# Values projected behind pairs 3 and 4, selection copies between key loads, and zero products ahead of three pairs, in an attention block on eight cores

## The chip, the cores and the metric

The kernel runs on one Trainium2 chip, the same program on all 8 cores, each with its own batch row of 512 tokens. The metric is the device time of one execution in microseconds (us), that of the slowest core. A core has five engines that run side by side: TensorE (PE), VectorE (DVE), ScalarE (ACT), GpSimd (POOL), and SyncE (SP), which here only issues transfers. They wait for each other by semaphores. Each engine works through its own list of instructions in order, and a transfer (DMA) that ACT or SP issues stands in that same list.

## What is computed

Each core computes, for x of 512 tokens by 128 features:

```python
xn = _layernorm(x, axis=-1)
# attention: 16 heads of 8, with a relative position term
q, k, v = proj(Wq, bq), proj(Wk, bk), proj(Wv, bv)
attn = jnp.einsum('bhld,bhrd->bhlr', q, k) * scale
dist = jnp.clip(arange(L)[None, :] - arange(L)[:, None], -64, 8) + 64
rel = jnp.einsum('bhld,lrd->bhlr', q, dist_emb[dist]) * scale
attn = jax.nn.softmax(attn + rel, axis=-1)
out = einsum('bhlr,bhrd->bhld', attn, v) -> [B, L, H];  out @ Wo.T + bo
# feed-forward: 64 scalars, each widened to 16 and summed back
s = jnp.einsum('btd,dm->btm', xn, Win) + bin_
h = jax.nn.relu(s[..., None] * W1 + b1)
g = jnp.einsum('btmh,mh->btm', h, W2) + b2
x + attention + (g @ Wout + bout)
```

## The kernel before

**Stages.** After loading and layer norm, PE projects q and k. ACT and DVE write them as a 16-bit high part and a 16-bit low part. Then the main loop runs over steps k = 0 to 42. Its pieces are:

- *Maximum of pair k* (k = 0 to 31). For 16 queries and all 16 heads PE computes the scores against all 512 keys into two PSUM banks (the "base" product with `kh`, line 400, then the relative term with `toep`, line 418). DVE reduces each bank to a row maximum in `mcol` (line 732, two reductions a pair). The banks come from a ring of four, later three. PE may write a bank only when DVE has read its former content (`a_free`).
- *Row c*, after pairs 4, 8, 12 and so on: PE turns the maxima of one 64-query chunk (line 503), DVE casts them to `mrow` (line 652), and SP writes them by two small transfers into `qbd` (line 313), where they are subtracted as part of the product.
- *Exponential of unit i* at step k = i + 7. A unit is one chunk of 64 queries against 128 keys. PE multiplies `kst` by `qbd` (lines 453 and 465) and, for keys near the diagonal, adds the relative term (line 478). ACT takes the exponential (line 821). Unit 0 may start only when all of `kst` and `qbd` has landed (`d_kst`, `d_qbd`), row 0 has landed (`d_m0`), and the values are copied (`c_v`).
- *Values* (line 492), four steps of every eight, from k = 12.

**Around the change.** At k = 0 and 1 PE chooses low parts of q (`select`), which ends in `b_sel`. ACT then copies the four selected banks to `bqc` (line 784). At k = 2 and 3, after the maximum products, PE projects the values of two token tiles each (line 637) into the first of those four banks. At k = 2 it waits for the first copy of line 784, since it overwrites that bank. ACT copies the result to `vrow` (line 789) and computes ten of the sixteen MLP activations (line 792), the other six between exponentials. POOL spreads q into `bd` (line 269) and the copies `bqc` into `bq3` (line 276), chunk after chunk in the order 0, 2, 1, 3, 4 and so on. Pair 8 and unit 4 wait for the sets of chunks 2 and 1.

ACT's list issues four key loads (`load_keys`, line 264, on `kst`) between `b_sel` and its copies. SP's list issues eight loads of the high part of q (`load_diagonal`, line 259), then the write of the low part (line 295), two key loads, and four loads of the low part, which wait for that write to land.

`keep_busy(n, bank)` multiplies zeros by zeros, n products of 128x512. The kernel before has them only at its start; line 542 is this helper's.

Of the kernel before, what the change touches and what calls it, by code (L numbers as in the profile page):

```python
# [16 lines left out]
NH, D = 16, 8  # L17
# [4 lines left out]
LT = L // P  # L22
# [42 lines left out]
TA = TL + P  # L65
# [69 lines left out]
PLAN, _ = ring_plan()  # L135
# [16 lines left out]
def build(nc, x, early, late, toep_raw, out):  # L152
# [3 lines left out]
    with ExitStack() as ctx:  # L156
# [44 lines left out]
        vrow = sb("vrow", [P, LT, NH, VW])  # L201
# [13 lines left out]
        ps_b, ps_o = ps[:, B0:B0 + 4], ps[:, O_BANK]  # L215
# [25 lines left out]
        NQDMA = 12  # L241
        NG = 10

        RELU0 = 10

        def out_cols(i):

# [6 lines left out]
        def load_diagonal(eng, a, x):  # L254

            for g in range(2):
                for r in range(2):
                    row = 64 * g + 2 * D * a + D * r
                    eng.dma_start(qbd[row:row + D, :, r], q_d[x][g, :, r].rearrange("s d q -> d s q")).then_inc(d_qbd, 16)
# [18 lines left out]
        with nc.Block() as block:  # L278
            @block.sync
            def _(sp):  # L280
                for n, d_x in ((0, d_x0), (2, d_x1)):
                    sp.dma_start(base[:, n:n + 2], x[n * P:(n + 2) * P].rearrange("(t p) f -> p t f", p=P)).then_inc(d_x, 16)

                sp.wait_ge(d_x1, 16)
                sp.dma_start(traw[:], toep_raw).then_inc(d_toep, 16)
                sp.dma_start(lw[:], late).then_inc(d_late, 16)

                sp.wait_ge(c_qn, 1)
                sp.dma_start(q_d[0].rearrange("g s r d q -> (g s r d) q"), qnh[:]).then_inc(d_q[0], 16)
                sp.wait_ge(d_q[0], 16)  # L290
                sp.wait_ge(c_qbd0, 1)
                load_diagonal(sp, 0, 0)
                load_diagonal(sp, 1, 0)
                sp.wait_ge(c_qnl, 1)
                sp.dma_start(q_d[1].rearrange("g s r d q -> (g s r d) q"), qnl[:]).then_inc(d_q[1], 16)
                sp.wait_ge(d_k[1], 16)
                sp.wait_ge(c_kst0, 1)
                load_keys(sp, 1, 1, 0, TA, d_kst)
                sp.wait_ge(d_q[1], 16)
                load_diagonal(sp, 2, 1)  # L300
                for c in range(NCH):
                    if c == 1:

                        sp.wait_ge(d_k2[0], 16)
                        load_keys(sp, 0, 0, TA, TW, d_kst2)
                        load_keys(sp, 2, 0, TA, TW, d_kst2)
                        sp.wait_ge(d_k2[1], 16)
                        load_keys(sp, 1, 1, TA, TW, d_kst2)
                    sp.wait_ge(w_free, c + 1)
                    for u in range(2):  # L310
                        dst = bass.AP(qbd, MROW * 8 * L + CH * c + 2 * GQ * u, [[64 * 8 * L, 2], [L, HG], [1, 2 * GQ]])
                        src = bass.AP(mrow, (u * 2 + c % 2) * 2 * P, [[2 * 4 * P, 2], [2 * GQ, HG], [1, 2 * GQ]])
                        sp.dma_start(dst, src).then_inc(d_m[c % 2], 16)
                for n in range(LT):
                    sp.wait_ge(o_ev, 3 * max(n, 2) + 3)
                    sp.dma_start(out[n * P:(n + 1) * P], base[:, n]).then_inc(d_out, 16)
                sp.wait_ge(d_out, 16 * LT)
# [58 lines left out]
            def _(pe):  # L376
# [211 lines left out]
                for k in range(NSTEP):  # L588
                    if k == 1:
                        pe.wait_ge(c_s, 1)  # L590
                    if k == 2:
                        pe.wait_ge(c_kl, 3)
                    i = k - AHEAD
                    if i == 0:

# [30 lines left out]
                    if k < 2:  # L626
# [3 lines left out]
                        m = select(1, range(HG * k, HG * k + HG))  # L630
                        if k == 1:
                            m.then_inc(b_sel, 1)
                    if k in (2, 3):
                        if k == 2:
                            pe.wait_ge(c_bqc, 1)
                        for n in (2 * k - 4, 2 * k - 3):
                            m = nc.tensor.matmul(ps_b[:, 0, n * P:(n + 1) * P], xT[:, n * P:(n + 1) * P], lw[:, L_WV:L_WV + H],  # L637
                                                 start=(n == 0), stop=True, skip_group_check=True)
                        if k == 3:
                            m.then_inc(v_full, 1)  # L640
                    for step, what, n in EVENTS:
                        if step == k:
# [101 lines left out]
            def _(act):  # L744
# [33 lines left out]
                act.wait_ge(d_k[0], 16)  # L778
                act.wait_ge(c_kst0, 1)
                load_keys(act, 0, 0, 0, TA, d_kst)  # L780
                load_keys(act, 2, 0, 0, TA, d_kst)
                act.wait_ge(b_sel, 1)
                for n in range(4):
                    nc.scalar.copy(bqc[:, 4 * n:4 * n + 4].rearrange("p h b -> p (h b)"), ps_b[:, n]).then_inc(c_bqc, 1)
                act.dma_start(k_d[0].rearrange("g s r k -> (g s r) k")[:, TA:TW], kh[:, KT0 + TA:KW]).then_inc(d_k2[0], 16)
                act.wait_ge(c_kl, 3)
                act.dma_start(k_d[1].rearrange("g s r k -> (g s r) k")[:, TA:TW], kl[:, TA:TW]).then_inc(d_k2[1], 16)
                act.wait_ge(v_full, 1)
                nc.scalar.copy(vrow[:, :, :, 0:D], ps_b[:, 0].rearrange("p (n h d) -> p n h d", n=LT, h=NH)).then_inc(c_v, 1)

                def mlp_relu(k):
                    nc.scalar.activation(relu[:, k], s_in[:], ACT.Relu, bias=lw[:, L_B1 + k:L_B1 + k + 1],  # L792
# [1 line left out]

                act.wait_ge(c_s, 1)
                act.wait_ge(d_late, 16)
                for k in range(RELU0):
                    mlp_relu(k)

                def take_sums(lt):  # L800
# [72 lines left out]
```

## Time and profile before

| | before |
|---|---|
| time, median of 2 runs | 92.63 us (92.12 to 93.14) |
| the profiled execution: time | 92.83 us |
| the profiled execution: span of the slowest core (core 6) | 91.1 us |
| spans of all cores | 88.5 to 91.1 us |
| PE busy, share of the span | 75.1 us, 82% |
| DVE | 57.1 us, 63% |
| ACT | 54.1 us, 59% |
| POOL | 50.6 us, 56% |

The span runs from the first to the last instruction of a core; the time has 1.73 us more around it. Times in the trace count from the start of that core's span. The granted clock is the share of full speed that the chip gives TensorE: 1.00 is 2.4 GHz, 0.50 is 1.2 GHz. The page shows it in 40 slices. On core 6 it stands at full speed for eight slices, at half for about seven and a half, and at full speed after that.

### The profile page before, as it was taken

Reading aid. Unit: us, or ns where it says so; the run is one execution under the profiler, and the core shown is the slowest. Engines: PE = TensorE matmul, PEld = TensorE weight load, DVE = VectorE, ACT = ScalarE, POOL = GpSimd, SP = SyncE. Lnnn points to the kernel's source line nnn. Section 1 sums busy time; section 2 is a strip of 40 time slices with the busy share of each in tenths; the row PEclk is TensorE's granted clock in tenths of the full one; section 3 lists DMA queues with packets and bytes.
Section 4 is the critical chain, followed back from the end, with each engine's and each line's share of the span. In section 5 each row is a group of like instructions: output and inputs, shape, how many; then the busy total and the mean of one; then the engine's idle time right before and its main releaser. Section 6 shows DMA issues by size and latency. Waiting matters only on the chain.

```text
span 91.1 us, 4136 instructions; the slowest of 8 cores (88.5 to 91.1 us)
## 1 busy us (share of the span) xinstructions
PE 75.1 (82%) x1665; PEld 49.7 (55%) x1665; DVE 57.1 (63%) x122; ACT 54.1 (59%) x74; POOL 50.6 (56%) x52
## 2 busy tenths in 40 slices
PE   2996978379679999899888999898899995898530
PEld 1342455146245677666666667675666764677310
DVE  4187579915998966686889758879768722200130
ACT  3326878083999565967666657357484369575200
POOL 6960246999999999999798999830000000000000
PEclk9999999955555557999999999999999999999997
DMA  0836014682013000000000000000000000020000
GB/s 11 195 66 234 0 65 143 174 233 58 4 51 87 1 7 0 8 0 7 0 11 0 7 1 7 0 12 0 7 0 8 0 8 0 26 67 0 0 0 29
DMA packets 4161, 3.48 MB, mean 38 GB/s; under 512 B 816, under 2 KB 4016, under 8 KB 4144
## 3 DMA queue, kind: packets, MB, share of 16 engines
q1 hardware_dynamic: 3104, 2.30, 9.0%
q10 hardware_dynamic: 1040, 0.93, 4.0%
q8 instruction: 13, 0.21, 0.9%
q14 instruction: 4, 0.03, 0.2%
HBM read 2.23 MB, written 0.98 MB: 35 GB/s over the span
## 4 chain that ended last, share of the span: by engine, by line
PE 53%; DVE 16%; issue 11%; DMA 7%; ACT 6%; ACTq 2%; DVEq 1%
PE ps L492 12%; PE ps L400 11%; DVE mcol L732 8%; PE ps L418 6%; PE ps L465 5%; PE ps L478 5%; PE ps L453 4%; DMA ew<-early 4%; DMA keys_hi<-kh 3%; PE ps L637 3%; ACT prob L821 2%; DVE mrow L652 2%; ACTq L264 2%; PE ps L536 2%; DVE oT L664 1%
## 5 line engine op out<-in xcount | busy, mean ns | idle before, releaser
L732 DVE TENSOR_REDUCE mcol<-ps 128x1 f16<-128x512 f32 x64 | 41.5, 686 | 12.2 <-PE ps L418 11.9
L821 ACT ACTIVATE prob<-ps 128x1024 f32<-128x1024 f32 x32 | 32.4, 1024 | 18.6 <-PE ps L478 12.4
L400 PE MATMUL ps<-kh,bd 64*128 64x24 f16 (+32 forms) x126 | 14.8, 314 | 3.4 <-DVE mcol L732 2.8
L492 PE MATMUL ps<-prob,vrow 128*16 128x128 f32 x512 | 16.8, 273 | 0.4 <-ACT prob L821 0.4
L276 POOL TENSOR_TENSOR bq<-bqc,m4h 128x512 f16<-128x512 f16 x16 | 16.2, 1041 | 0.1
L492 PEld LDWEIGHTS ps<-prob,vrow 128*16 128x16 f32 x512 | 12.2, 97 | 1.8 <-issue 0.8
L366 POOL TENSOR_TENSOR relu<-relu 128x1024 f32<-128x1024 f32 (+2 forms) x6 | 8.7, 1456 | 1.2 <-POOL relu L362 0.5
L465 PE MATMUL ps<-qbd,kst 64*128 64x64 f16 x224 | 8.9, 201 | 0.3 <-PE ps L465 0.3
L478 PE MATMUL ps<-bq,toep 128*128 128x64 f16 x182 | 8.7, 202 | 0.3 <-issue 0.3
L418 PE MATMUL ps<-toep,bq 128*32 128x76 f16 (+8 forms) x256 | 8.7, 221 | 0.0
L792 ACT ACTIVATE relu<-s_in,lw 128x256 f32<-128x256 f32 x16 | 8.6, 593 | 0.0
L269 POOL TENSOR_TENSOR bd<-qnh,m8h 128x512 f16<-128x512 f16 x7 | 7.2, 1040 | 2.4 <-DVE bd L269 2.4
L400 PEld LDWEIGHTS ps<-kh,bd 64*128 64x128 f16 x126 | 4.9, 100 | 6.4 <-issue 6.1
L465 PEld LDWEIGHTS ps<-qbd,kst 64*128 64x128 f16 x224 | 6.1, 100 | 3.4 <-issue 2.2
L478 PEld LDWEIGHTS ps<-bq,toep 128*128 128x128 f16 x182 | 6.9, 103 | 1.6 <-issue 0.4
L453 PE MATMUL ps<-qbd,kst 64*128 64x128 f16 x144 | 7.6, 233 | 0.0
L418 PEld LDWEIGHTS ps<-toep,bq 128*32 128x32 f16 x256 | 4.0, 98 | 6.3 <-issue 5.6
L362 POOL TENSOR_TENSOR relu<-relu,lw 128x2048 f32<-128x2048 f32 x2 | 7.2, 3606 | 0.0
L542 PE MATMUL ps<-idle 128*128 128x512 f16 x19 | 5.8, 474 | 1.6 <-DVE idle L672 1.6
L660 DVE RECIPROCAL rden<-ps 128x16 f32<-128x16 f32 x4 | 1.0, 252 | 9.3 <-PE ps L522 9.3
L453 PEld LDWEIGHTS ps<-qbd,kst 64*128 64x128 f16 x144 | 4.5, 100 | 3.1 <-issue 2.5
L542 PEld LDWEIGHTS ps<-idle 128*128 128x128 f16 x19 | 2.1, 117 | 4.8 <-issue 3.7
(86 smaller groups left out, 73.1 us busy)
## 6 DMA issues: line engine op xcount, KB each, us to landing
lw<-late SPq DMA_DIRECT2D x1, 440.0 KB, 3.9
base<-x SPq DMA_DIRECT2D x2, 128.0 KB, 3.5
qbd<-q_heads_hi SPq DMA_DIRECT2D x8, 32.0 KB
kst<-keys_hi ACTq DMA_DIRECT2D x4, 64.0 KB, 2.6
qbd<-mrow SPq DMA_DIRECT2D x16, 1.0 KB
out<-base SPq DMA_DIRECT2D x4, 64.0 KB, 1.5
traw<-toep_raw SPq DMA_DIRECT2D x1, 224.0 KB, 3.2
ew<-early ACTq DMA_DIRECT2D x1, 203.5 KB, 3.3
```

What stands on the lines that cost most here:

```text
L276: return op(to[:, b0:b1], frm.unsqueeze(3).broadcast_to(shape), m4h[:].unsqueeze(1).unsqueeze(1).broadcast_to(shape), ALU.mult)
L366: nc.gpsimd.tensor_tensor(half[:, 0:m], half[:, 0:m], half[:, m:2 * m], ALU.add).then_inc(g_step, 1)
L400: nc.tensor.matmul(ps[:, bank, k0:k1], w, kh[rows64, off + k0:off + k1], start=(k0 == 0), stop=True, skip_group_check=True, tile_position= ...
L418: m = nc.tensor.matmul(ps[32 * b:32 * b + 32, bank, k0:c1], blocks[:, q0 // J, HG * s:HG * s + HG].rearrange("p h j -> p (h j)"), toep[:, ...
L453: m = nc.tensor.matmul(ps_b[:, bank + g, 2 * CH * s:2 * CH * (s + 1)].rearrange("p (r q) -> p r q", r=2), kst[rows64, s, k0:k0 + P], qbd[r ...
L465: m = nc.tensor.matmul(exp_banks(i)[n][:, h:h + 2], kst[rows64, s, k0:k0 + P], qbd[rows64, s, :, q0 + BQ * n:q0 + BQ * (n + 1)], start=(tu ...
L478: m = nc.tensor.matmul(exp_banks(i)[n][:, :, at:at + J], toep[:, y0 - q:y0 - q + P], bq3[:, q // J], start=False, stop=True, skip_group_ch ...
L492: m = nc.tensor.matmul(ps_o[32 * (h % 4):32 * (h % 4) + VW, h // 4 * P:(h // 4 + 1) * P], vrow[:, rt, h], prob[:, lt % 2, rt, :, h], start ...
L542: nc.tensor.matmul(ps[:, bank, 0:cols], idle[:, 0:P], idle[:, 0:cols], start=True, stop=True)
L732: nc.vector.tensor_reduce(mcol[:, k // GC, u % 2, s, u // 2:u // 2 + 1], ps[:, PLAN["max", 2 * k + n][0]], AX_X, ALU.max, negate=True).the ...
L792: nc.scalar.activation(relu[:, k], s_in[:], ACT.Relu, bias=lw[:, L_B1 + k:L_B1 + k + 1], scale=lw[:, L_W1 + k:L_W1 + k + 1]).then_inc(r_fu ...
L821: nc.scalar.activation(dst, src, ACT.Exp, scale=SCALE).then_inc(e_done, 1)
```

## The change

It makes five edits.

1. The values are projected at k = 3 and 4 instead of 2 and 3. The wait for the first selection copy moves to k = 3 with them.
2. ACT's two key loads of slice 2 move from ahead of the four selection copies to between the second and the third.
3. SP writes the low part of q after four of the eight high-part loads instead of after all eight.
4. ACT computes four activations, then the copy to `vrow`, then four more, and eight instead of six between exponentials (`RELU0` is 8).
5. PE computes two zero products of 128x512 ahead of each of the pairs 3, 5 and 6, into the bank that this pair's first reduction will read.

```diff
-        RELU0 = 10
+        RELU0 = 8
...
                 load_diagonal(sp, 0, 0)
-                load_diagonal(sp, 1, 0)
                 sp.wait_ge(c_qnl, 1)
                 sp.dma_start(q_d[1].rearrange("g s r d q -> (g s r d) q"), qnl[:]).then_inc(d_q[1], 16)
+                load_diagonal(sp, 1, 0)
...
                     if k == 2:
                         pe.wait_ge(c_kl, 3)
+                    if k in (3, 5, 6):
+
+                        bank, before = PLAN["max", 2 * k]
+                        wait_bank(before)
+                        keep_busy(2, bank)
...
-                    if k in (2, 3):
-                        if k == 2:
+                    if k in (3, 4):
+                        if k == 3:
                             pe.wait_ge(c_bqc, 1)
-                        for n in (2 * k - 4, 2 * k - 3):
+                        for n in (2 * k - 6, 2 * k - 5):
...
-                        if k == 3:
+                        if k == 4:
                             m.then_inc(v_full, 1)
...
                 load_keys(act, 0, 0, 0, TA, d_kst)
-                load_keys(act, 2, 0, 0, TA, d_kst)
                 act.wait_ge(b_sel, 1)
                 for n in range(4):
                     nc.scalar.copy(bqc[:, 4 * n:4 * n + 4].rearrange("p h b -> p (h b)"), ps_b[:, n]).then_inc(c_bqc, 1)
+                    if n == 1:
+                        load_keys(act, 2, 0, 0, TA, d_kst)
...
-                act.wait_ge(v_full, 1)
-                nc.scalar.copy(vrow[:, :, :, 0:D], ps_b[:, 0].rearrange("p (n h d) -> p n h d", n=LT, h=NH)).then_inc(c_v, 1)
...
-                for k in range(RELU0):
+                for k in range(RELU0 // 2):
+                    mlp_relu(k)
+                act.wait_ge(v_full, 1)
+                nc.scalar.copy(vrow[:, :, :, 0:D], ps_b[:, 0].rearrange("p (n h d) -> p n h d", n=LT, h=NH)).then_inc(c_v, 1)
+                for k in range(RELU0 // 2, RELU0):
                     mlp_relu(k)
```

On PE this is the list at pairs 3 and 4. L400 with 128x72 begins pair 3, L400 with 128x88 begins pair 4. L637 and, after the change, L642 are the value projections, and L542 the zero products.

```order
 L418 MATMUL ps<-toep,bq 32x56 x8
-L637 MATMUL ps<-lw,xT 128x128 x2
+L542 MATMUL ps<-idle 128x512 x2
 L400 MATMUL ps<-kh,bd 128x72 x2
 L400 MATMUL ps<-kh,bd 128x440 x2
 L418 MATMUL ps<-toep,bq 32x72 x8
-L637 MATMUL ps<-lw,xT 128x128 x2
+L642 MATMUL ps<-lw,xT 128x128 x2
 L400 MATMUL ps<-kh,bd 128x88 x2
```

The projection that stood between pairs 2 and 3 now stands behind pair 3, and two zero products stand in its old place. Its second half stands behind row 0 (L503), between pairs 4 and 5, with two more zero products behind it:

```order
 L503 MATMUL ps<-ident,mcol 4x128 x2
+L642 MATMUL ps<-lw,xT 128x128 x2
+L542 MATMUL ps<-idle 128x512 x2
 L400 MATMUL ps<-kh,bd 128x104 x2
 L400 MATMUL ps<-kh,bd 128x408 x2
```

So pair 5 (L400 with 128x104) follows row 0 by four more products than before. On ACT this is the list before, from the write of the low key part to the first activation:

```order
16 L777 DMA keys_lo<-kl 128x512
17 L264 DMA kst<-keys_hi 16x4x512 x4
18 L784 CAST bqc<-ps 128x512 x4
19 L785 DMA keys_hi<-kh 128x384
20 L787 DMA keys_lo<-kl 128x384
21 L789 COPY vrow<-ps 128x64x8
22 L792 ACTIVATE relu<-s_in,lw 128x256 x10
```

And this is the same stretch after the change:

```order
16 L782 DMA keys_lo<-kl 128x512
17 L264 DMA kst<-keys_hi 16x4x512 x2
18 L788 CAST bqc<-ps 128x512 x2
19 L264 DMA kst<-keys_hi 16x4x512 x2
20 L788 CAST bqc<-ps 128x512 x2
21 L791 DMA keys_hi<-kh 128x384
22 L793 DMA keys_lo<-kl 128x384
23 L796 ACTIVATE relu<-s_in,lw 128x256 x4
24 L804 COPY vrow<-ps 128x64x8
25 L796 ACTIVATE relu<-s_in,lw 128x256 x4
```

Two of the key loads that stood ahead of all four copies now stand between them, and the copy to `vrow` stands behind four activations.

## Rows read from the trace of the kernel before

**Rows 1.** Spans and mean granted clock by core.
```profile
core 1: 89.3 us, clock 0.942
...
core 3: 88.5 us, clock 0.947
...
core 6: 91.1 us, clock 0.901
```

**Rows 2.** Stretches, core 6: from:to length, busy (instructions) by engine, clock, DMA.
```profile
16.00:18.30 2.30, 0.85 (x35) 0.38 (x20) 2.30 (x5) 0.26 (x1) 2.30 (x4) 1.00 0.63 172
18.40:35.40 17.00, 15.18 (x226) 9.42 (x228) 12.26 (x21) 12.68 (x22) 16.93 (x18) 0.50 0.21 56
```

**Rows 3.** Stretches, core 1, same columns.
```profile
17.00:21.00 4.00, 2.34 (x32) 1.51 (x32) 2.64 (x5) 2.48 (x5) 3.97 (x5) 1.00 0.79 214
21.00:24.20 3.20, 1.53 (x30) 0.77 (x30) 3.20 (x7) 3.20 (x8) 3.20 (x5) 1.00 0.17 49
24.30:31.10 6.80, 5.96 (x106) 3.80 (x102) 5.66 (x11) 5.12 (x8) 6.80 (x8) 0.50 0.18 46
```

**Rows 4.** Stretches, core 3, same columns.
```profile
24.60:31.40 6.80, 6.38 (x121) 4.44 (x122) 5.70 (x10) 5.37 (x8) 6.80 (x8) 0.50 0.16 42
```

**Rows 5.** Timeline, core 6: start, length, engine, line, operation [idle before, releaser].
```profile
16.15 1.79 ACTq L264 DMA_DIRECT2D kst<-keys_hi  x4
...
17.36 1.28 DVE L732 TENSOR_REDUCE mcol<-ps 128x1 f16<-128x512 f32 x2
...
18.04 0.59 ACT L784 CAST bqc<-ps 128x512 f16<-128x512 f32 x1 [2.27 <-issue]
...
18.77 1.19 PE L637 MATMUL ps<-lw,xT 128*128 128x128 f32 x4 [1.70 <-ACT bqc L784]
...
20.81 1.29 DVE L732 TENSOR_REDUCE mcol<-ps 128x1 f16<-128x512 f32 x2 [2.16 <-PE ps L418]
...
24.52 3.68 DVE L732 TENSOR_REDUCE mcol<-ps 128x1 f16<-128x512 f32 x6 [0.16 <-PE ps L418]
```

**Rows 6.** Timeline, core 3, pairs 3 to 8.
```profile
19.59 0.71 PE L637 MATMUL ps<-lw,xT 128*128 128x128 f32 x4
19.75 1.89 DVE L732 TENSOR_REDUCE mcol<-ps 128x1 f16<-128x512 f32 x3 [1.01 <-PE ps L418]
...
21.19 0.27 PE L503 MATMUL ps<-ident,mcol 128*4 128x128 f16 x2 [0.38 <-DVE mcol L732]
...
21.79 0.40 PE L400 MATMUL ps<-kh,bd 64*128 64x104 f16 x4 [0.33 <-DVE mcol L732]
21.91 4.26 DVE L732 TENSOR_REDUCE mcol<-ps 128x1 f16<-128x512 f32 x7
...
22.11 0.26 PE L418 MATMUL ps<-toep,bq 128*32 128x88 f16 x8
```

**Rows 7.** Timeline, core 6, the start: weight loads of zero products.
```profile
4.86 2.04 PEld L542 LDWEIGHTS ps<-idle 128*128 128x128 f16 x10 [0.16 <-issue]
```

**Rows 8.** Timeline, core 6, base products of pairs 10, 11 and 13.
```profile
30.43 0.61 PE L400 MATMUL ps<-kh,bd 64*128 64x184 f16 x4
...
32.62 0.62 PE L400 MATMUL ps<-kh,bd 64*128 64x200 f16 x4
...
37.65 0.39 PE L400 MATMUL ps<-kh,bd 64*128 64x232 f16 x4 [0.24 <-DVE mcol L732]
```

**Rows 9.** Timeline, core 3, relative term of unit 4, base product of pair 13.
```profile
31.55 0.64 PE L478 MATMUL ps<-bq,toep 128*128 128x64 f16 x16
...
35.20 0.40 PE L400 MATMUL ps<-kh,bd 64*128 64x232 f16 x4
```

**Rows 10.** Timeline, core 6, SP's issues and POOL's spreads.
```profile
16.81 0.35 SPq L295 DMA_DIRECT2D q_heads_lo<-qnl  x1
...
19.57 1.30 SPq L259 DMA_DIRECT2D qbd<-q_heads_lo  x4
...
20.23 8.03 POOL L276 TENSOR_TENSOR bq<-bqc,m4h 128x512 f16<-128x512 f16 x8
```

**Rows 11.** Timeline, core 1, row 0's transfers and unit 0.
```profile
23.03 1.23 SPq L313 DMA_DIRECT2D qbd<-mrow  x2
...
25.55 1.04 PE L453 MATMUL ps<-qbd,kst 64*128 64x128 f16 x16 [0.71 <-DMA qbd<-mrow]
```

## The prediction

> **What bounds the kernel now.** I read the spans of the cores first. The slowest core sets the time, so I ask why core 6 ends at 91.1 us and core 3 at 88.5 [rows 1]. Next I read the granted clock in stretches. Core 6 runs at half clock for 17.0 us, from 18.4 [rows 2]. Cores 1 and 3 do so for 6.8 us, from 24.3 and 24.6 [rows 3, 4]. Between cores 6 and 3 that is 10.2 us of half clock for 2.6 us of span, or 0.25 us per us.
>
> Then the timeline finds a point from which the cores agree, the base product of pair 13. Core 6 starts it at 37.65 [rows 8] and has 53.45 us left. Core 3 starts it at 35.20 [rows 9] and has 53.3 left. So everything behind pair 13 takes about 53.4 us on either, and the difference lies ahead of it.
>
> Last I look at what PE does before the clock falls. On core 6 PE is busy 0.85 us in the 2.30 ahead of the fall [rows 2]. The timeline names the gap. ACT issues four key loads from 16.15 for 1.79 us. Its first selection copy starts behind them, at 18.04. PE waits 1.70 us for that copy before it projects values at 18.77. Pair 3 stands behind the projection, so DVE, done with pair 2 at 18.64 (17.36 + 1.28), idles 2.16 us [rows 5]. On core 1 the clock survives this gap, with PE busy 2.34 us of 4.00, and falls after the next stretch, 1.53 of 3.20 busy, where PE only feeds DVE pair by pair [rows 3].
>
> There are thus two costs: an idle of DVE, the engine that sets the pace of pairs 3 to 7, and a half clock that makes PE the bound of pairs 10 to 12.
>
> **The change part by part.** I work on core 6, with full-clock prices from core 3.
>
> *Projection behind pair 3, copies between key loads.* Two key loads take half of 1.79 us, so the first copy runs from about 17.1 to 17.7. PE no longer needs it before pair 3. PE ends pair 2 at 17.07 (18.77 - 1.70). Two zero products cost 0.4 us (ten weight loads of such products take 2.04 us at full clock [rows 7], so 0.20 each). Pair 3 takes 0.40 for base and 0.26 for the relative term, as pair 5 on core 3 [rows 6]. It is ready at 18.2, before DVE is free at 18.64. DVE starts pair 3 at 18.64 instead of 20.81: 2.17 us won.
>
> *Row 0, second projection, zeros before pair 5.* Core 3 at full clock shows the next piece: three reductions from 19.75, row product 21.19 to 21.46, last reduction of pair 4 from 21.91 [rows 6]. Shifted by 19.75 - 18.64 = 1.11, the row product ends at 20.35 and DVE is done with pair 4 at 21.91 - 1.11 + 0.61 = 21.4 (4.26 us for seven reductions is 0.61 each). Before pair 5's data PE now has 0.71 of projection, 0.4 of zeros, 0.40 of base, half of the 0.26 and some 0.15 to the release: 22.1. DVE idles 0.7 us, a loss that the change adds. At pair 6 the zeros are hidden: PE is through by 23.3 and DVE takes pair 6 at 22.1 + 1.22 = 23.3. The reductions of pairs 5 to 7 end at 22.1 + 6 x 0.61 = 25.8. Before they ended at 24.52 + 3.68 = 28.20 [rows 5]. Gain to here: 2.4 us.
>
> *Pairs 8 to 12.* From the end of pair 7's reductions to pair 13 core 6 needed 37.65 - 28.20 = 9.45 us, core 3 35.20 - 26.17 = 9.0. At half clock a step with a near unit takes 2.19 us (pair 10 to 11 [rows 8]). At full clock its PE work is 0.40 + 0.26 + 0.64 + about 0.3 for the unit's scores [rows 6, 9], that is 1.6. Core 6 had three such steps at half clock and core 3 two. With none, both come to 9.45 - 1.8 = 7.7 and 9.0 - 1.2 = 7.8. I take 7.8.
>
> *Transfers.* SP's write of q's low part is issued about 1 us earlier than 16.81, and the four loads that wait for it follow earlier than 19.57 [rows 10]. That is no gain by itself. It keeps unit 0, which PE would start near 24.2 instead of 26.8, from waiting. Core 1 shows the danger: unit 0 waited 0.71 us for row 0's transfers, issued at 23.03, to land 2.5 us later [rows 11]. Row 0 is now cast at about 20.9 and lands by 23.6, in time. Row 1 would be cast at 27.0 and land by 29.5, while PE wants unit 4 at about 29.2. Bounds for the new waits are 0 and 0.71; I take 0.3.
>
> *POOL.* Its spreads are one chain, eight in 8.03 us from 20.23 [rows 10], and don't move: the copies come 0.9 us earlier, but POOL is busy until 20.2 anyway. Pair 8 needs the fourth spread (24.25) and comes at 25; unit 4 needs the sixth (26.25) and comes at 29; pair 12 needs the eighth (28.26) and comes at 31. The cover is only 0.8 us at pair 8 and is used up if PE gains more than I say.
>
> *Activations.* Their number is the same. Two more stand between exponentials 13 and 15, where ACT idles. Cost 0. `vrow` is done near 22, before unit 0.
>
> *Sum, full clock throughout:* 25.8 + 7.8 + 0.3 = 33.9 for pair 13, plus 53.4 gives a span of 87.3, against 91.1.
>
> **Does the clock hold?** This decides between the two best cases. Up to pair 6 I think it does: the gap is filled, and from 17 to 23 PE has pairs, projections and zeros, some 85% busy. The thin place is pairs 7 to 10. There are no zeros and no projections there; PE feeds DVE and adds 0.33 us of scores a step for the far units 0 to 2, then waits for pair 7's reductions before row 1. From 24.2 on I count some 74% busy (scores 0.33 three times, base and relative term 0.66 twice, row 0.27, in 3.4 us). Core 1 was at 1.53 of 3.20, 48%, ahead of its fall, and at 2.34 of 4.00, 58%, where it kept the clock, but there fp32 projections were part of the work [rows 3]. By busy time pairs 7 to 10 should hold. But busy time is not all: core 6 stayed at half clock for 17.0 us while PE was busy 15.18 of them, 89% [rows 2], with the same kind of small products on half the array's rows. The rows allow both. Eight cores have to hold, and the slowest counts.
>
> The Trainium skill bears on this (TensorE: Matmul & The Clock Gate, "A second HAM failure mode: psum-queue depth-cycling"): cycling through PSUM banks leaves small idle pieces between groups of matmuls often enough for the clock to swing between its levels. Core 1's fall without a long gap agrees. By this rule the fall comes all the same at pairs 7 to 10, where no filler stands, and the span is the 88.6 of the first case below instead of 87.3.
>
> If some core falls at 26 to 30, it meets two near steps at half clock, 1.2 us, or 6.8 us of half clock at 0.25, 1.7 us. I take 1.3: span 88.6.
>
> **The cases.**
>
> *1. The gap is gone, but on at least one core the clock falls later and for less long.* Span 88.6, time 88.6 + 1.73 = 90.3. The profiled 92.83 is 0.2 above the median, so 90.1 on that scale; I say **90.0 us**. Chance 0.48. Its own range is 89.3 to 91.0.
>
> *2. Full clock on all cores to the last stage.* Span 87.3, time 88.8. Chance 0.30. For it speaks the busy share of pairs 7 to 10, against it core 6's 89% at half clock and that all eight cores must hold.
>
> *3. The clock still falls near 20 on some core.* Then the change gives the DVE idle of 2.2 us back, but at half clock a pair of zero products costs 0.85, and at pairs 5 and 6 that stands in DVE's way: 2 x 0.85 on top of a projection of 1.2. About 1.0 us is left, 91.6, and to 92.5 if later waits eat more. Chance 0.16.
>
> *4. Slower.* One mechanism: zero products at half clock hold the banks at pairs 3, 5 and 6 for 2.6 us in all, and the longer half clock that follows returns the 2.2. Slower by 2% (1.9 us) needs a core that falls before pair 3, as core 6 did at 18.4, and stays low longer than its 17.0 us. The start of zeros at 17.1 speaks against it. Time about 94.5. Chance 0.03.
>
> *5. No difference, because another chain holds pair 13*, such as POOL's or the transfers of row 1. The covers above speak against it. Time 92.3. Chance 0.03.
>
> A difference of 2% is about what a measurement of this kernel can tell from none; it lies at 90.8. Faster takes case 2 and nearly all of case 1: 0.77. Within 2% takes the rest of case 1, case 3 and case 5: 0.20. Slower: 0.03. The range must hold cases 1 and 2 and a little of case 3: 88.3 to 91.4.
>
> **What would show it.** The value projections should not wait for line 788, and DVE should have no idle over 0.2 us before pair 3, but 0.5 to 0.7 before pair 5. Pair 7's reductions should end near 25.8. The granted clock should be full on all cores until at least 26. If it is full until the last stage everywhere, case 2 holds; half-clock stretches of 3 to 7 us that begin at 26 to 30 mean case 1. Pair 13 should start at 33.9 on cores that keep the clock and near 35.2 on the slowest. Unit 4 may wait for row 1's transfer by some tenths. The prediction is wrong if the clock still falls before 22, if pair 8 or unit 4 waits for POOL, or if the part behind pair 13 is no longer 53.4 us.

## The result and the profile after

| | before | after |
|---|---|---|
| time, median | 92.84 us (10 runs, 92.12 to 96.03) | 89.77 us (11 runs, 89.37 to 91.92) |
| the profiled execution: time | 92.83 us | 89.39 us |
| its slowest core's span | 91.1 us (core 6) | 87.6 us (core 2) |
| spans of all cores | 88.5 to 91.1 us | 86.6 to 87.6 us |
| lowest mean granted clock of a core | 0.901 | 0.979 |

The ratio is 0.968 with an interval of 0.964 to 0.973: faster. More runs of the kernel before were made beside the changed one, so its median is now 92.84. In some executions the cores of one die run longer at a lower granted clock; the medians here count these executions and the ratios leave them out, so a ratio need not be the quotient of its two medians.

These lines of the page of the changed kernel stand for the whole span: the busy time of each engine, the granted clock in 40 slices, and the groups of the row maxima (`mcol`) and of the zero products (`idle`) with busy time, mean ns of one, and idle time before them.

```profile
span 87.6 us, 4151 instructions; the slowest of 8 cores (86.6 to 87.6 us)
PE 73.5 (84%) x1671; PEld 48.0 (55%) x1671; DVE 56.9 (65%) x122; ACT 54.0 (62%) x74; POOL 50.6 (58%) x52
PEclk9999999999999999999999999999999999999995
L737 DVE TENSOR_REDUCE mcol<-ps 128x1 f16<-128x512 f32 x64 | 41.1, 685 | 8.9 <-PE ps L418 8.6
L542 PE MATMUL ps<-idle 128*128 128x512 f16 x25 | 8.7, 506 | 1.6 <-DVE idle L677 1.6
```

No slice but the last stage is below full clock, where core 6 had 17.0 us at half [rows 2]. PE issues six products more and is busy less. DVE's reductions do the same work, but on the page of the kernel before they had more idle ahead of them:

```profile
L732 DVE TENSOR_REDUCE mcol<-ps 128x1 f16<-128x512 f32 x64 | 41.5, 686 | 12.2 <-PE ps L418 11.9
```

It was 12.2 us and is now 8.9, so that 3.3 us of the 3.5 us of span are idle of DVE that is gone.

The stretches of core 2 answer to [rows 2]: from:to, length, then the busy time with its count of instructions for PE, PEld, DVE, ACT and POOL, the granted clock, the DMA share and GB/s.

```profile
17.00:23.00 6.00, 5.45 (x73) 2.55 (x72) 5.45 (x10) 5.67 (x12) 6.00 (x7) 1.00 0.62 157
23.00:30.00 7.00, 5.26 (x136) 3.48 (x137) 6.65 (x12) 5.30 (x8) 7.00 (x8) 1.00 0.18 45
30.00:80.00 50.00, 45.98 (x1239) 33.36 (x1235) 32.50 (x60) 33.30 (x38) 28.54 (x22) 1.00 0.03 8
```

PE is 91% busy from 17 to 23 and 75% from 23 to 30, and the clock is 1.00 in all three. The timeline of the same core follows the steps of the prediction and answers to [rows 5] (start, length, engine, line, operation with the count of instructions in the row, and the idle before with its releaser):

```profile
16.27 4.27 DVE L737 TENSOR_REDUCE mcol<-ps 128x1 f16<-128x512 f32 x7
...
17.33 0.58 ACT L788 CAST bqc<-ps 128x512 f16<-128x512 f32 x1 [1.46 <-PE ps L568]
17.37 0.90 ACTq L264 DMA_DIRECT2D kst<-keys_hi  x2
...
18.25 0.71 PE L642 MATMUL ps<-lw,xT 128*128 128x128 f32 x4
...
19.39 2.08 ACT L796 ACTIVATE relu<-s_in,lw 128x256 f32<-128x256 f32 x4
...
21.84 2.07 ACT L796 ACTIVATE relu<-s_in,lw 128x256 f32<-128x256 f32 x4
22.03 4.28 DVE L737 TENSOR_REDUCE mcol<-ps 128x1 f16<-128x512 f32 x7 [0.55 <-PE ps L418]
...
24.31 0.62 PE L453 MATMUL ps<-qbd,kst 64*128 64x128 f16 x16 [0.26 <-POOL bq L276]
...
24.81 1.94 ACT L829 ACTIVATE prob<-ps 128x1024 f32<-128x1024 f32 x2 [0.91 <-PE ps L453]
...
29.09 0.29 PE L465 MATMUL ps<-qbd,kst 64*128 64x64 f16 x8 [0.25 <-DMA qbd<-mrow]
...
33.60 0.39 PE L400 MATMUL ps<-kh,bd 64*128 64x232 f16 x4 [0.18 <-DVE mcol L737]
```

The 2.16 us that DVE idled before pair 3 are gone: it runs seven reductions without a gap. The first selection copy starts at 17.33 instead of 18.04, and the value projection no longer waits for it. DVE idles 0.55 us before pair 5, which is new. ACT is done with its eight activations at 23.91 and then idles 0.91 us until PE brings the first scores. Pair 13 starts at 33.60, against 37.65 before on the slowest core [rows 8].

### The profile page after: what moved, and what is told of

Its sections match the earlier page's. It is cut to its first block, busy times and chain, and to the rows that moved or that the text cites. A ratio compares the mean times of both kernels' runs of the same rounds, so it can differ in the third digit from the quotient of the medians.

```text
span 87.6 us, 4151 instructions; the slowest of 8 cores (86.6 to 87.6 us)
## 1 busy us (share of the span) xinstructions
PE 73.5 (84%) x1671; PEld 48.0 (55%) x1671; DVE 56.9 (65%) x122; ACT 54.0 (62%) x74; POOL 50.6 (58%) x52
## 4 chain that ended last, share of the span: by engine, by line
PE 58%; DVE 18%; issue 13%; ACT 4%; DMA 2%; SPq 1%; DVEq 1%; ACTq 0%
PE ps L492 13%; DVE mcol L737 11%; PE ps L542 8%; PE ps L400 7%; PE ps L465 5%; PE ps L478 5%; PE ps L418 5%; PE ps L453 3%; PE ps L522 3%; ACT prob L829 2%; DVE mrow L657 2%; PE ps L536 2%; DMA qbd<-mrow 2%; DVE oT L669 2%; PE ps L556 1%
## 5 line engine op out<-in xcount | busy, mean ns | idle before, releaser
L492 PE MATMUL ps<-prob,vrow 128*16 128x128 f32 x512 | 17.3, 273 | 0.7 <-ACT prob L829 0.4
L400 PE MATMUL ps<-kh,bd 64*128 64x24 f16 (+32 forms) x126 | 12.6, 272 | 2.5 <-DVE mcol L737 2.0
L542 PE MATMUL ps<-idle 128*128 128x512 f16 x25 | 8.7, 506 | 1.6 <-DVE idle L677 1.6
L465 PE MATMUL ps<-qbd,kst 64*128 64x64 f16 x224 | 8.2, 191 | 0.6 <-PE ps L465 0.3
L418 PE MATMUL ps<-toep,bq 128*32 128x76 f16 (+8 forms) x256 | 8.2, 208 | 0.0
L478 PE MATMUL ps<-bq,toep 128*128 128x64 f16 x182 | 7.9, 194 | 0.2 <-issue 0.2
L400 PEld LDWEIGHTS ps<-kh,bd 64*128 64x128 f16 x126 | 4.5, 94 | 6.1 <-issue 5.6
L465 PEld LDWEIGHTS ps<-qbd,kst 64*128 64x128 f16 x224 | 5.5, 94 | 3.4 <-issue 2.0
L453 PE MATMUL ps<-qbd,kst 64*128 64x128 f16 x144 | 7.0, 218 | 0.3 <-POOL bq L276 0.3
L478 PEld LDWEIGHTS ps<-bq,toep 128*128 128x128 f16 x182 | 6.1, 98 | 1.4 <-issue 0.3
L542 PEld LDWEIGHTS ps<-idle 128*128 128x128 f16 x25 | 2.8, 122 | 5.8 <-issue 5.2
L453 PEld LDWEIGHTS ps<-qbd,kst 64*128 64x128 f16 x144 | 4.1, 94 | 3.2 <-issue 2.6
```

The lines of the kernel that those rows point to most:

```text
L400: nc.tensor.matmul(ps[:, bank, k0:k1], w, kh[rows64, off + k0:off + k1], start=(k0 == 0), stop=True, skip_group_check=True, tile_position= ...
L418: m = nc.tensor.matmul(ps[32 * b:32 * b + 32, bank, k0:c1], blocks[:, q0 // J, HG * s:HG * s + HG].rearrange("p h j -> p (h j)"), toep[:, ...
L453: m = nc.tensor.matmul(ps_b[:, bank + g, 2 * CH * s:2 * CH * (s + 1)].rearrange("p (r q) -> p r q", r=2), kst[rows64, s, k0:k0 + P], qbd[r ...
L465: m = nc.tensor.matmul(exp_banks(i)[n][:, h:h + 2], kst[rows64, s, k0:k0 + P], qbd[rows64, s, :, q0 + BQ * n:q0 + BQ * (n + 1)], start=(tu ...
L478: m = nc.tensor.matmul(exp_banks(i)[n][:, :, at:at + J], toep[:, y0 - q:y0 - q + P], bq3[:, q // J], start=False, stop=True, skip_group_ch ...
L492: m = nc.tensor.matmul(ps_o[32 * (h % 4):32 * (h % 4) + VW, h // 4 * P:(h // 4 + 1) * P], vrow[:, rt, h], prob[:, lt % 2, rt, :, h], start ...
```

## The experiments

Ratios are to the kernel before on the same chip. Kernels that were sent together share those runs: the first four, the next four, and the last four. A *fall* is a stretch at half clock (1.2 GHz) ahead of the last stage, read from the windows and the timeline of each core of the profiled execution.

| kernel | median us | ratio (95% interval) | falls in the profiled execution | pair 13 starts |
|---|---|---|---|---|
| without the zeros | 90.65 | 0.976 (0.963 to 0.989) | 4 cores, at 22.8 to 25.1, 3.4 us each | 32.9 to 34.0 |
| zeros alone | 92.50 | 0.995 (0.991 to 1.000) | 6 cores, at 18.4 to 20.5, 3.4 to 6.8 us | 34.9 to 37.2 |
| edits 1 and 2 alone | 92.37 | 0.995 (0.991 to 0.999) | 8 cores, at 19.2 to 25.0, 6.8 to 13.7 us | 35.3 to 36.8 |
| edits 1, 2 and 5 | 92.22 | 0.994 (0.990 to 0.999) | 8 cores, at 26.2 to 29.5, 3.4 to 6.8 us | 35.3 to 36.3 |
| edit 4 undone | 92.02 | 0.986 (0.981 to 0.992) | 8 cores, at 26.2 to 28.9, 3.4 to 6.8 us | 35.2 to 36.2 |
| edit 3 undone | 90.21 | 0.958 (0.949 to 0.967) | none | 33.2 to 34.0 |
| edit 4 alone | 92.88 | 0.999 (0.993 to 1.005) | 8 cores, at 18.3 to 24.5, 3.4 to 13.7 us | 34.7 to 37.3 |
| zeros at pairs 3 and 6 | 89.61 | 0.961 (0.954 to 0.967) | 1 core, at 26.1, 3.4 us | 32.9 to 34.1 |
| the changed kernel again | 89.85 | 0.966 (0.959 to 0.974) | none | 33.1 to 33.6 |
| zeros at 3 and 6 again | 89.44 | 0.960 (0.953 to 0.968) | 1 core, at 25.9, 3.4 us | 32.7 to 33.7 |
| zeros at 3, 6 and 7 | 89.42 | 0.961 (0.953 to 0.969) | none | 32.7 to 33.8 |
| zeros at 3, 6, 7 and 8 | 91.36 | 0.981 (0.975 to 0.988) | none | 32.9 to 34.5 |

### The changed kernel without its zeros

```diff
-                    if k in (3, 5, 6):
-
-                        bank, before = PLAN["max", 2 * k]
-                        wait_bank(before)
-                        keep_busy(2, bank)
```

> The changed kernel without its six zero products; the moves of projection, copies, loads and activations stay. Theory 'gap': it was the 1.7 us gap at pair 3 that cost the clock, and the zeros only add an idle of 0.55 us of DVE ahead of pair 5. Then every core keeps full clock to the last stage, that idle is gone, and the ratio to the kernel before is 0.960 to 0.966, below the changed kernel's 0.968. Theory 'zeros': without them pairs 5 to 7 leave PE too little to do, as on core 1 of the kernel before, and the granted clock falls at 22 to 25 us for about 7 us on most cores. Then pair 13 starts near 35.0 instead of 33.6 and the ratio is 0.980 to 0.990.

The stretches around the fall on core 0:

```profile
21.70:25.10 3.40, 1.91 (x51) 1.17 (x50) 3.40 (x7) 2.94 (x6) 3.40 (x5) 1.00 0.28 70
25.20:28.50 3.30, 3.30 (x64) 2.29 (x63) 3.14 (x6) 2.12 (x3) 3.30 (x4) 0.50 0.09 21
```

Before the fall PE was busy 56% of the time and DVE all of it, so PE only fed DVE, as on core 1 before [rows 3]. DVE has no idle before pair 5 here. Four of eight cores fell; in the changed kernel none did. The mean granted clock of each core, which every execution gives, says the same of all six executions: 28 of 48 values lie under 0.97, against 2 of 48 for the changed kernel in its repeat, on another chip. (A value above 0.97 doesn't exclude a fall: core 0 here fell for 3.4 us and has 0.976.) The zeros thus hold the clock behind pair 5. What this is worth is less sure: in the profiled execution the spans are 86.7 to 87.4, no longer than with zeros, and pair 13 is as early. The median is 0.9 higher, the ratio lies between those of the two theories, and its interval overlaps with that of the changed kernel.

### The zeros alone, in the kernel before

```diff
+                    if k in (3, 5, 6):
+
+                        bank, before = PLAN["max", 2 * k]
+                        wait_bank(before)
+                        keep_busy(2, bank)
```

> The kernel before with the zero products ahead of pairs 3, 5 and 6 and nothing else. PE still waits 1.7 us for the first selection copy at pair 2. Theory 'gap': cores whose clock falls at 18 to 20 still lose it, each pair of zeros then costs 0.85 us there, the slowest core ends at 90.5 to 92 us and the ratio is 0.99 to 1.02. Theory 'zeros': the zeros hold or bring back the clock after the gap, no core is at half clock for more than 7 us, and the ratio is 0.975 to 0.985.

Core 5, the stretches and then the gap in the timeline:

```profile
15.00:18.40 3.40, 1.86 (x79) 1.03 (x65) 3.40 (x7) 1.11 (x2) 3.40 (x5) 1.00 0.50 132
18.50:25.20 6.70, 6.31 (x42) 2.96 (x42) 3.00 (x6) 3.95 (x9) 6.60 (x7) 0.50 0.41 117
```

```profile
18.89 1.19 PE L642 MATMUL ps<-lw,xT 128*128 128x128 f32 x4 [1.73 <-ACT bqc L789]
...
19.87 1.06 PE L542 MATMUL ps<-idle 128*128 128x512 f16 x2
...
21.78 1.29 DVE L737 TENSOR_REDUCE mcol<-ps 128x1 f16<-128x512 f32 x2 [3.04 <-PE ps L418]
```

The gap stays, on this core the clock falls in it, and two zero products at half clock take 1.06 us, so DVE now idles 3.04 us instead of 2.16. In return the stretch at half clock is at most 6.8 us instead of 17.0. Half a per cent is left. Full clock alone does not bring the time either: cores 3 and 7 keep it to the last stage here and end at 88.9 and 89.0 us, where core 3 of the kernel before ended at 88.5 with 6.8 us at half clock [rows 1, 4].

### The two moves on PE and ACT alone

The kernel before with edits 1 and 2 of the change:

```diff
-                    if k in (2, 3):
-                        if k == 2:
+                    if k in (3, 4):
+                        if k == 3:
                             pe.wait_ge(c_bqc, 1)
...
-                load_keys(act, 2, 0, 0, TA, d_kst)
...
+                    if n == 1:
+                        load_keys(act, 2, 0, 0, TA, d_kst)
```

> The kernel before with edits 1 and 2 only: projection behind pairs 3 and 4, two key loads between the copies. Compared with the run that has all but the zeros it shows what edits 3 and 4 are worth. If they are worth nothing, as predicted, both have the same ratio within 0.004. If ACT's later vrow copy or the later write of q's low part delays unit 0, DVE or PE waits for a transfer or for line 789 ahead of unit 0 by 0.3 to 1.5 us and the ratio is 0.005 to 0.015 higher.

Core 2's stretches, and behind them core 0's timeline at unit 2:

```profile
17.00:20.60 3.60, 2.47 (x43) 1.38 (x39) 3.60 (x7) 2.05 (x4) 3.60 (x5) 1.00 0.74 219
20.70:34.20 13.50, 11.25 (x188) 7.22 (x190) 9.94 (x18) 10.36 (x18) 13.50 (x14) 0.50 0.13 34
```

```profile
27.81 0.61 PE L453 MATMUL ps<-qbd,kst 64*128 64x128 f16 x8 [1.85 <-ACT prob L822]
```

DVE was busy for all of the 3.60 us before the fall: the gap is gone, and the clock falls all the same, on every core. So the gap was not the only thing that took the clock, and 2.16 us of DVE idle removed bring half a per cent by themselves. The timeline row was new to both theories. PE waits 1.85 us for ACT: the exponential of unit 0 could not start until the ten activations were through. The run also answers what was asked of it: edits 1 to 4 without zeros have the ratio 0.976, edits 1 and 2 have 0.995. The 0.019 between them belong to edits 3 and 4, which the prediction put at nothing.

### Edits 1, 2 and 5, without 3 and 4

```diff
-        RELU0 = 8
+        RELU0 = 10
...
+                load_diagonal(sp, 1, 0)
                 sp.wait_ge(c_qnl, 1)
...
-                load_diagonal(sp, 1, 0)
...
+                act.wait_ge(v_full, 1)
+                nc.scalar.copy(vrow[:, :, :, 0:D], ps_b[:, 0].rearrange("p (n h d) -> p n h d", n=LT, h=NH)).then_inc(c_v, 1)
...
-                for k in range(RELU0 // 2):
-                    mlp_relu(k)
-                act.wait_ge(v_full, 1)
-                nc.scalar.copy(vrow[:, :, :, 0:D], ps_b[:, 0].rearrange("p (n h d) -> p n h d", n=LT, h=NH)).then_inc(c_v, 1)
-                for k in range(RELU0 // 2, RELU0):
+                for k in range(RELU0):
                     mlp_relu(k)
```

> Edits 1, 2 and 5: the changed kernel without the earlier write of q's low part and with ten activations in one piece behind the vrow copy. If edits 3 and 4 only keep cover, the ratio is that of the changed kernel, 0.968 within 0.004, and unit 0 still starts near 24.3. If they carry part of the gain, unit 0's exponential waits for the last of the ten activations (they would end near 26.4, 1.5 us behind unit 0's scores at 24.8), PE waits for it at unit 2, and pair 13 starts 0.5 to 1.5 us later than 33.6: ratio 0.973 to 0.985.

With the zeros the clock holds until 26.2, but then it falls on all eight cores. Core 3's timeline shows where:

```profile
21.41 5.05 ACT L798 ACTIVATE relu<-s_in,lw 128x256 f32<-128x256 f32 x10
...
27.50 0.61 PE L453 MATMUL ps<-qbd,kst 64*128 64x128 f16 x8 [1.54 <-ACT prob L827]
```

The ratio, 0.994, is practically that of the moves alone, and higher than either expectation allowed. One of the two edits that are missing here must carry most of the gain of the whole, and it was to be worth nothing.

### The changed kernel with edit 4 undone

ACT's part of the diff above, alone.

> The changed kernel with edit 4 undone: vrow copied first, then ten activations in one piece. Theory 'ACT list': the ten activations end near 26.4, 1.5 us behind unit 0's scores, PE waits about 1.5 us for the first exponential before unit 2, and the clock falls at 26 to 30 us. Then the ratio is that of the run without edits 3 and 4, 0.990 to 0.996. Theory 'transfers': edit 3 carried the gain by bringing unit 0's operands earlier. Then this run stays near the changed kernel, 0.968 to 0.974.

Core 3's timeline, then its stretches:

```profile
21.27 0.59 ACT L795 COPY vrow<-ps 128x512 f32<-128x512 f32 x1 [2.08 <-PE ps L642]
21.75 5.05 ACT L798 ACTIVATE relu<-s_in,lw 128x256 f32<-128x256 f32 x10
...
24.49 0.62 PE L453 MATMUL ps<-qbd,kst 64*128 64x128 f16 x16 [0.26 <-POOL bq L276]
...
26.70 1.91 ACT L827 ACTIVATE prob<-ps 128x1024 f32<-128x1024 f32 x2
...
27.85 0.61 PE L453 MATMUL ps<-qbd,kst 64*128 64x128 f16 x8 [1.54 <-ACT prob L827]
...
29.21 1.92 DVE L737 TENSOR_REDUCE mcol<-ps 128x1 f16<-128x512 f32 x3 [1.78 <-PE ps L418]
```

```profile
17.00:26.60 9.60, 7.51 (x116) 3.73 (x114) 9.05 (x17) 7.39 (x15) 9.60 (x11) 1.00 0.53 135
26.70:33.40 6.70, 5.55 (x108) 4.17 (x108) 4.02 (x8) 4.83 (x7) 6.70 (x8) 0.50 0.01 3
```

This is the clearest result of the set. PE works at unit 0's scores from 24.49 on, ACT works at its ten activations until 26.8, and exponential 0 comes 1.9 us later than in the changed kernel (26.70 against 24.81). PE then waits 1.54 us to write unit 2's scores over a bank that exponential 0 must have read. DVE's next maxima stand behind those scores in PE's list, and DVE idles 1.78 us. The clock falls on each of the eight cores, and pair 13 starts at 35.2 to 36.2 instead of 33.0 to 33.6. How much of that is the wait and how much the half clock that follows was not separated.

Edit 4 has two parts. The first row shows that the order counts: the copy to `vrow` waits 2.08 us for PE's second projection, and no activation can start before it, while in the changed kernel four run in that time (from 19.39). Two activations more ahead of exponential 0 are about 1.0 us of its delay (5.05 us for ten), so the order must be the larger part; no run takes the two apart. The ratio, 0.986, lies a little below the 0.990 to 0.996 that was expected, with an interval that overlaps with that of the run without edits 3 and 4.

### The changed kernel with edit 3 undone

```diff
+                load_diagonal(sp, 1, 0)
                 sp.wait_ge(c_qnl, 1)
                 sp.dma_start(q_d[1].rearrange("g s r d q -> (g s r) d q"), qnl[:]).then_inc(d_q[1], 16)
-                load_diagonal(sp, 1, 0)
```

> The changed kernel with edit 3 undone: q's low part is written after all eight loads of the high part. Theory 'ACT list': row 0's transfers go out up to 0.7 us later, unit 0 waits at most that, and the slack ahead of row 1 takes it up: ratio 0.967 to 0.973. Theory 'transfers': 0.985 to 0.995, with PE waiting over 1 us for a transfer into qbd.

The ratio is 0.958, that of the changed kernel 0.968 and in its repeat 0.966, with intervals that overlap. Pair 13 starts at 33.2 to 34.0, no core falls before the last stage. The order of SP's issues is worth nothing that these runs can tell, though it does set a wait on single cores. Core 3:

```profile
24.91 0.62 PE L453 MATMUL ps<-qbd,kst 64*128 64x128 f16 x16 [0.94 <-DMA qbd<-mrow]
```

Unit 0 waits 0.94 us for row 0's transfers here, and pair 13 starts at 33.98, the latest of the eight.

### Edit 4 alone, in the kernel before

ACT's edit of `RELU0` and of the copy to `vrow`, alone.

> The kernel before with edit 4 alone. There the activations ended at 27.50, just when unit 0's scores were done (27.3), since the projection gap and the half clock held PE back by as much. So edit 4 alone has nothing to win while the gap is there: ratio 0.993 to 1.003. If the activations bounded the kernel before by themselves, 0.975 to 0.985.

Core 5, the slowest with a span of 91.2:

```profile
19.20:32.70 13.50, 12.06 (x164) 7.01 (x164) 10.18 (x18) 9.06 (x16) 13.50 (x15) 0.50 0.27 76
```

By itself the edit changes nothing, 0.999. The kernel before, core 6, shows why: its ten activations end at 27.50, when the first half of these scores, unit 0's, is just done.

```profile
22.47 5.03 ACT L792 ACTIVATE relu<-s_in,lw 128x256 f32<-128x256 f32 x10
26.79 1.04 PE L453 MATMUL ps<-qbd,kst 64*128 64x128 f16 x16
```

With edit 4, core 5 here, ACT is through early and waits for PE instead:

```profile
22.85 2.07 ACT L790 ACTIVATE relu<-s_in,lw 128x256 f32<-128x256 f32 x4
27.88 1.94 ACT L823 ACTIVATE prob<-ps 128x1024 f32<-128x1024 f32 x2 [2.95 <-PE ps L453]
```

### Zeros at pairs 3 and 6 only

```diff
-                    if k in (3, 5, 6):
+                    if k in (3, 6):
```

> The changed kernel with zero products ahead of pairs 3 and 6 only. Ahead of pair 5 they and the projection made DVE idle 0.55 us; ahead of pair 6 they are hidden. If the zeros at pairs 3 and 6 are enough for the clock (the run without any lost it on four cores at 22.8 to 25.1 for 3.4 us), DVE has no idle before pair 5, pair 13 starts at 33.1 to 33.3 and the ratio is 0.962 to 0.967. If the pair 5 zeros were needed, cores fall as without any zeros and the ratio is 0.972 to 0.980.

Seven cores start pair 13 at 32.9 to 33.7 and end at 86.4 to 87.2. Core 7 falls at 26.1 for 3.4 us, starts pair 13 at 34.1 and ends at 88.1. Here the late fall costs a core about 1.1 us. It is not always so much: in the repeat below the core that falls starts pair 13 at 33.7, against 32.7 to 33.4 on the others, and ends at 87.5 while one that keeps the clock ends at 87.6.

### The last set: the changed kernel and three placements of the zeros

Sent together, so that they share a chip. The changed kernel as it is:

> The changed kernel as it is, as a yardstick for the other three of this set. Ratio 0.966 to 0.970. Pair 13 starts at 33.3 to 33.7 on cores with full clock. If the reading of the other runs is right, DVE again idles 0.55 us ahead of pair 5, and at most one or two cores lose the clock, for 3.4 us from about 26.

The edit `if k in (3, 6):` again:

> Zero products ahead of pairs 3 and 6 only, again, beside the changed kernel. If the removed idle of 0.55 us is worth its time, the ratio lies 0.003 to 0.006 below the changed kernel's. If the lost zeros of pair 5 cost the clock on one core in many executions, as in the profiled one (core 7, from 26.1 for 3.4 us, 88.1 us against 86.4 to 87.2), the two cancel and the ratios agree within 0.003.

Then `if k in (3, 6, 7):`

> Zero products ahead of pairs 3, 6 and 7: as many as in the changed kernel, but the last two at pair 7, where PE waits 0.3 us for DVE anyway. If it is filler in the thin stretch from pair 7 on that keeps the last cores at full clock, no core falls, all spans are 86.3 to 87.3, and the ratio is 0.955 to 0.963. If filler at pair 7 only delays unit 0, unit 0 starts 0.2 to 0.4 us later and the ratio is that of zeros at 3 and 6.

And `if k in (3, 6, 7, 8):`

> Zero products ahead of pairs 3, 6, 7 and 8. Pair 8's stand before unit 1's scores, where PE would later wait 0.5 us for pair 7's reductions. If the clock still fell on a core in the run with zeros at 3, 6 and 7, these should stop it and the ratio is the lowest of the set, 0.954 to 0.962. If they are one filler too many, unit 1's exponential or pair 8 comes 0.4 us later and the ratio is 0.003 to 0.006 above that run.

With zeros at 3 and 6 core 1 shows what those at pair 5 cost, in the timeline, and core 6 what they hold, in the stretches:

```profile
20.31 5.09 DVE L737 TENSOR_REDUCE mcol<-ps 128x1 f16<-128x512 f32 x8
...
21.13 0.59 PE L542 MATMUL ps<-idle 128*128 128x512 f16 x2
```

```profile
22.00:25.90 3.90, 2.48 (x59) 1.38 (x59) 3.73 (x8) 2.95 (x6) 3.90 (x5) 1.00 0.34 76
26.00:29.30 3.30, 3.30 (x68) 2.30 (x65) 3.05 (x6) 2.00 (x3) 3.30 (x5) 0.50 0.04 7
```

DVE runs eight reductions without the 0.55 us of idle before pair 5, but one core of eight falls at 25.9. With zeros at 7 too none falls before the last stage, and none of the 48 mean clocks lies under 0.97. The spans are not all at 86.3 to 87.3, as was expected for that: they run from 86.1 to 88.0, and the median is that of zeros at 3 and 6. Both medians, 89.44 and 89.42, are 0.4 us under the 89.85 of the changed kernel on the same chip. The intervals of the ratios overlap, so this is not certain, and no better version was found.

Zeros at pair 8 as well lose 1.9 us against that, a ratio higher by 0.020 where 0.003 to 0.006 were expected. Core 5's timeline shows one part:

```profile
26.57 0.69 DVE L737 TENSOR_REDUCE mcol<-ps 128x1 f16<-128x512 f32 x1 [0.88 <-PE ps L418]
```

DVE waits 0.88 us for pair 8, behind the zeros. On most cores pair 8 now starts 1.78 us behind pair 7 instead of 1.16. But the larger part lies behind pair 13, which takes 54.6 to 55.5 us on the eight cores instead of 53.4 to 54.4, and most of that at the very end. The last output transfer of core 0 is issued here first with zeros at 3, 6 and 7, then with those at 8 too:

```profile
83.82 0.33 SPq L316 DMA_DIRECT2D out<-base  x1
```

```profile
85.12 0.33 SPq L316 DMA_DIRECT2D out<-base  x1
```

The spans are 86.1 and 88.5, so that 2.3 us follow the issue in the one and 3.4 in the other. It is so on every core: 2.3 to 2.4 us with zeros at 3, 6 and 7, and 3.3 to 3.8 with those at 8. On the two pages the queue of instructions differs as well, 14 packets instead of 13, here with the zeros at 3, 6 and 7 and then with those at 8:

```profile
q8 instruction: 13, 0.21, 1.0%
```

```profile
q8 instruction: 14, 0.23, 1.0%
```

That one more block of code is fetched near the end and delays it would fit both, but no run took this apart.

## Why the prediction was right, and where it was not

The forecast of 90.0 us, faster, lies 0.2 us from the median, and the range holds it. In the profiled execution the way there is that of case 2, not that of case 1 from which the 90.0 came, so that the number is closer than its reasons: this part is luck.

**Projection behind pair 3: right.** DVE has no idle there. **Row 0, second projection, zeros before pair 5: right.** 0.7 us of idle was forecast and 0.55 came, although a pair of zero products took 0.59 us (the row of the last set) and not 0.4; pair 7's reductions were to end at 25.8 and end at 25.7 (22.03 + 6 x 0.61). The placement with pairs 3 and 6 confirms the cause: without the zeros at pair 5 the idle is gone. **Pairs 8 to 12: right at full clock.** From 25.7 to 33.6 are 7.9 us, where 7.8 + 0.3 stood. **Transfers: right.** Unit 4 waits 0.25 us for row 1, forecast 0.3, and the ratio of the run with edit 3 undone shows no gain by it. **POOL: right.** Pair 8 and unit 4 do not wait for it. The profile puts 0.26 us of idle before unit 0 down to POOL, but by the program unit 0 needs only the first two spreads, and they ended about 2 us earlier (eight in 8.02 us from 20.22). Zeros alone show the same 0.26 us on core 5 as `<-issue`, PE's own; what it is was not tried.

**Activations: wrong.** "Cost 0" counted the two activations that move behind exponentials and looked at when `vrow` is done. It did not ask what ends last at unit 0. Left whole, the ten activations take 5.05 us from 21.75 and end 2.3 us behind PE's first scores. Undone, edit 4 takes the ratio from 0.966 or 0.968 to 0.986. That is about 1.8 of the 3.1 us between the medians, the half clock that follows included, and yet the edit by itself is worth nothing (0.999). The sum came out all the same, since it was made as though ACT were free at 24.2, and edit 4 is what makes that true. POOL and the transfers were asked how much cover is left when PE comes earlier; ACT was not. Its eight activations with the copy between them end at 23.91, 0.4 us ahead of PE's first scores at 24.31. The ten would not.

**Does the clock hold: the weighing was wrong, the sizes fair.** Case 1, a late fall on at least one core, had 0.48; case 2 had 0.30. The profile shows full clock on all eight cores to the last stage, in both profiled executions. Three of the timed executions have one or two cores at a mean clock of 0.958 to 0.961, where the first profiled one has 0.979 to 0.997 and 3.4 us at half clock take 0.02 away (3.4 x 0.5 / 87.6). That speaks for a fall in a part of the executions; when it came, no trace shows. It may be a larger part, since with zeros at 3 and 6 core 7 fell at a mean of 0.977, which cores of the changed kernel have too. Its price, taken as 1.3 us, is about 1.1 where zeros at 3 and 6 showed it first, and less in the repeat. In the time of those three it hardly shows: they took 89.48, 89.77 and 89.92, around the same median. The longest execution, 91.92, has a core at 0.942 with a span of 90.2.

The Trainium skill (TensorE: Matmul & The Clock Gate, "A second HAM failure mode: psum-queue depth-cycling") says that small idle pieces between groups of matmuls that cycle through PSUM banks make the clock swing. The kernel without zeros, which falls on four cores with DVE busy throughout, agrees with it. The prediction drew from it that the fall would come all the same at pairs 7 to 10; there the trace of the changed kernel disagrees, with PE 75% busy and a clock of 1.00 from 23 to 30. With zeros at 3 and 6 only, one core of eight did fall at 26.

**The part behind pair 13: off by 0.6.** It took 54.0 us on core 2 (87.6 - 33.6), forecast 53.4. The forecast was read from cores 6 and 3, two of the lower ones: over all eight cores of the kernel before this part takes 53.3 to 54.0 us (core 0: 90.0 - 36.0), and in the changed kernel 53.4 to 54.0. So it hardly grew; it varies between cores, and the slowest core of the changed kernel is one on which it is longest. That it would no longer be 53.4 was one of the prediction's own signs of being wrong. On core 2 one step shows most of it:

```profile
63.26 0.40 PE L400 MATMUL ps<-kh,bd 64*128 64x488 f16 x4 [0.17 <-DVE mcol L737]
...
64.72 0.62 PE L492 MATMUL ps<-prob,vrow 128*16 128x128 f32 x12 [0.22 <-issue]
...
65.50 0.38 PE L400 MATMUL ps<-kh,bd 64*128 64x504 f16 x4
```

From pair 29 to pair 30 it takes 2.24 us, where core 0 takes 1.69 (63.53 to 65.22), with an idle in the middle of the values that the profile puts down to PE's own issue. Core 0 loses as much elsewhere: it takes 2.20 us from pair 21 to pair 22 (48.10 to 50.30), core 2 only 1.62. What stalls them was not tried.

**Where the median comes from.** By case 2 the span was 87.3, and with 1.73 around it 89.03 for the profiled execution. Pair 13 came 0.3 earlier, the part behind it took 0.6 more, and 1.79 instead of 1.73 lay around: 89.39. The profiled execution lies 0.38 under the median of 89.77. So 90.0 was met with 1.3 us for a late fall that the profiled execution did not have, in place of terms that were not in the sum.

**The rivals.** Case 3, a fall near 20 in spite of the change, did not come; the zeros without the moves gave it, and 92.5 us. Case 4, slower, did not come even there: zeros at half clock cost DVE 0.9 us more, and the low stretch was shorter. Case 5, another chain, did not come, but the undone edit 4 shows how near it was: there the chain is ACT's, and not POOL's or the transfers', which the prediction had named.

## What to carry to other kernels

Two moves that bring 0.5%, zeros that bring 0.5% and an edit that brings nothing alone brought 3.2% together (with edit 3, for which no effect was seen), since they take away bounds that stand one behind the other: first a copy behind transfers in ACT's list, then a block of activations in the same list, then the clock. So after an edit that brings one engine forward, ask of every other list what will now end last at the next meeting, and cost a move as nothing only with that check. Filler products belong where PE only feeds another engine and has slack; the pair of them where there was none made DVE idle 0.55 us, and one more ahead of pair 8 0.88 us.

## What the runs showed of the hardware that was not expected

With zero products the stretches at half clock were shorter: in the kernel before with zeros, six cores fell for 3.4 to 6.8 us, and without them all eight for 6.8 to 17.0 us, the longest with PE busy for 89% of it [rows 2]. Yet the time was nearly the same, 0.995, so the length of half clock by itself did not set it. Filling a gap did not hold the clock by itself: the moves alone fell on all eight cores for 6.8 to 13.7 us. And five more instructions in the whole program (4156 instead of 4151) went with about 1 us more behind the issue of the last output transfer on every core, the cause of which stays open.
